# Clearing a stage's semaphores inside the next stage instead of between two barriers

### What does this kernel compute?

```python
x = x + _L0_xattn_ref(_layernorm(x), ctx_512, ...)   # causal, head size 16
x = x + _L0_ffn_ref(_layernorm(x), ...)              # best 1 of 8 experts, one matrix each
x = x + _L1_xattn_ref(_layernorm(x), ctx_512, ...)   # latent attention, rotated queries and keys
x = x + _L1_ffn_ref(_layernorm(x), ...)              # ternary weights, silu gate, 1024 hidden
x = x + _L2_xattn_ref(_layernorm(x), ctx_512, ...)   # latent attention, rotated keys
x = x + _L2_ffn_ref(_layernorm(x), ...)              # best 1 of 8 experts, 512 hidden, and a shared one
x = x + _L3_xattn_ref(_layernorm(x), ctx_512, ...)   # as layer 2
x = x + _L3_ffn_ref(_layernorm(x), ...)              # best 6 of 64 experts, 128 hidden, and a shared one
```

### Which lines change?

recycle() with its two barriers is gone. turn() emits no instruction: it puts the semaphores in use aside as dead, gives those that were dead before back to the allocator, and lets the next stage take new ones, so that two sets exist at a time. clear_dead() emits the clears, and it is called in SyncE's program of the next stage: after the loads of weight pairs 2 and 3 in latent_layer, after the loads of the second group in the scores of layer 1, and after the first stores and loads in routed_layer. A further turn() stands between the attention and the experts of layers 2 and 3. s_loaded, which is used across that point, becomes a semaphore of the whole program for each layer. The feed-forward in three bfloat16 parts is the same before and after.

```diff
--- before.py
+++ after.py
@@ -47,20 +47,25 @@
 class Semaphores:
 
 
+
     def __init__(self, nc):
-        self.nc, self.ctx, self.used = nc, ExitStack(), []
+        self.nc, self.ctx, self.used, self.dead = nc, ExitStack(), [], None
 
     def new(self, name):
         self.used.append(self.ctx.enter_context(self.nc.semaphore(name)))
         return self.used[-1]
 
-    def recycle(self):
-        self.nc.all_engine_barrier()
-        for s in self.used:
-            self.nc.sync.sem_clear(s)
-        self.nc.all_engine_barrier()
-        self.ctx.close()
-        self.used = []
+    def turn(self):
+        if self.dead:
+            self.dead[0].close()
+        self.dead = (self.ctx, self.used)
+        self.ctx, self.used = ExitStack(), []
+
+    def clear_dead(self):
+        if self.dead:
+            for s in self.dead[1]:
+                self.nc.sync.sem_clear(s)
+            self.dead = (self.dead[0], [])
 
 
 class Mem:
@@ -720,6 +725,7 @@
             def _(sp):
                 load_pair(sp, 2, more_loaded[0])
                 load_pair(sp, 3, more_loaded[1])
+                Mem.sems.clear_dead()
                 for j in range(4, HP):
                     sp.wait_ge(m_made, (j - 4) // 2 + 1)
                     sp.wait_ge(kr_made, (j - 4) // 2 + 1)
@@ -1514,6 +1520,8 @@
                     if g > 1:
                         sp.wait_ge(piece_made, (g - 2) * PIECES + 9)
                     sp.dma_start(wa[:, CW[4]:CW[5]], a["L1_wa"][g, :, CW[4]:CW[5]]).then_inc(qr_loaded, 16)
+                    if g == 1:
+                        Mem.sems.clear_dead()
 
             @block.tensor
             def _(pe):
@@ -2353,6 +2362,7 @@
         G.pairs = G.sb("pairs", [P, 2, 2048])
         G.pair_loaded = [G.ctx.enter_context(nc.semaphore(f"pair_loaded{s}")) for s in range(2)]
         G.pair_loads = 0
+        G.s_loaded = {L: G.ctx.enter_context(nc.semaphore(f"s_loaded{L}")) for L in (2, 3)}
 
         def load_pairs(L):
             for p in range(2):
@@ -2375,7 +2385,7 @@
             XT = w.sb("XT", [P, KC, TOK])
             F = FirstFold(w, G)
             layer0(nc, a, G, XT, F)
-            sems.recycle()
+            sems.turn()
             qw = w.sb("qw", [P, 12, BANK])
             with Mem(nc, "L1a") as m:
                 SC = m.sb("SC", [P, NT, NH, HL])
@@ -2384,11 +2394,11 @@
                 load_pairs(2)
                 attend_and_feed(nc, G, SC, F, XT, q16, 2)
         for L, E in ((2, 8), (3, 64)):
-            sems.recycle()
+            sems.turn()
             with Mem(nc, f"L{L}w") as w:
                 sw1 = w.sb("sw1", [P, 4, KC, 2, P] if L == 2 else [P, 4, KC, P])
                 sw2 = w.sb("sw2", [P, 4, D])
-                s_loaded = w.sem("s_loaded")
+                s_loaded = G.s_loaded[L]
                 XT = w.sb("XT", [P, KC, TOK])
                 xn = w.sb("xn", [P, NT, D])
                 val = w.sb("val", [P, NT, E])
```

### What did one profiled run look like?

How to read it: one execution, slowest core, us unless ns; L and a number is a source line. 1 busy time by engine, 2 the same in 40 slices (tenths; PEclk the granted TensorE clock), 3 DMA queues, 4 the chain that set the end, 5 groups by cost and what they waited for, 6 DMA issues and landing times. The chain is left out here.

```text
span 1130.2 us, 16447 instructions
## 1 busy us (share of the span) xinstructions
PE 913.7 (81%) x5434; PEld 578.5 (51%) x5434; DVE 606.3 (54%) x1308; ACT 361.8 (32%) x790; POOL 373.8 (33%) x450
## 2 busy tenths in 40 slices
PE   4799885999997678978899888982999886999500
PEld 2555542565654565645477453441547654777400
DVE  3878512676679653453675311112577485777533
ACT  2255541323321243532333311210323234565300
POOL 1135560222223373330043133003023304777276
PEclk9899995999999799986999998995999996999855
DMA  7000005211000100006000776754400096666343
GB/s 285 1 1 1 1 1 185 74 33 42 1 1 0 66 1 1 1 20 229 4 1 1 325 285 234 278 208 133 138 1 1 13 430 246 201 201 204 117 123 111
DMA packets 40497, 118.59 MB, mean 105 GB/s; under 512 B 7648, under 2 KB 25888, under 8 KB 37856
## 3 DMA queue, kind: packets, MB, share of 16 engines
q1 hardware_dynamic: 29024, 76.90, 18.8%
q0 software_dynamic: 7104, 19.41, 6.3%
q10 hardware_dynamic: 4288, 21.25, 4.8%
HBM read 102.32 MB, written 15.20 MB: 104 GB/s over the span
## 5 line engine op out<-in xcount | busy, mean ns | idle before, releaser
L1897 POOL DMA_INDIRECT g_pairs<-xd,moe_tok x80 | 77.9, 974 | 65.8 <-DVE moe_tok L2268 40.7
L1551 PE MATMUL fold_q_ps<-L1q_XT,L1q_M 128*128 128x512 f32 x192 | 94.1, 619 | 6.2 <-PEq L61 6.2
L1661 DVE TENSOR_TENSOR g_pairs<-fold_q_ps,L1q_tab 128x512 f32<-128x512 f32 x96 | 59.5, 681 | 31.3 <-PE fold_q_ps L1551 31.3
L2034 PE MATMUL moe_ps<-f_wb,moe_hT 128*64 x256 | 63.8, 379 | 1.1 <-ACT moe_hT L2159 0.8
L1702 POOL TENSOR_TENSOR fold_step<-fold_minus_q,fold_sc 128x512 bf16<-128x512 bf16 x12 | 13.9, 1154 | 142.9 <-DVE fold_minus_q L1683 142.9
L289 PE MATMUL L_u_ps<-L_wffn,L_fT 128*128 128x512 f32 x128 | 61.0, 611 | 0.0
L1903 POOL DMA_INDIRECT L3w_xn<-ys,moe_slot x48 | 45.5, 948 | 31.6 <-DMA ys<-g_pairs 17.3
L1551 PEld LDWEIGHTS fold_q_ps<-L1q_XT,L1q_M 128*128 128x128 f32 x192 | 35.4, 195 | 39.3 <-issue 39.0
L982 POOL TENSOR_TENSOR lat_E<-lat_E,lat_total 128x1024 f32<-128x1024 f32 x14 | 26.7, 1908 | 73.7 <-DVE lat_total L1022 73.7
L109 POOL TENSOR_TENSOR lat_sm<-lat_sm,g_power 128x1 f32<-128x1 f32 x32 | 6.5, 203 | 123.9 <-DVE lat_sm L104 123.9
L2016 PE MATMUL moe_ps<-f_wa,moe_xT 128*64 x96 | 45.8, 622 | 0.8 <-DMA moe_wa_second<-in_L_wa 0.8
(11 more groups left out here) (391 smaller groups left out, 2299.2 us busy)
## 6 DMA issues: line engine op xcount, KB each, us to landing
moe_wa_second<-in_L_wa SPq DMA_DIRECT2D x12, 1024.0 KB, 4.9
ys<-g_pairs SPq DMA_DIRECT2D x80, 128.0 KB
g_pairs<-in_L_wa SPq DMA_DIRECT2D x8, 768.0 KB, 6.3
lat_more<-in_L_wa SPq DMA_DIRECT2D x8, 768.0 KB, 6.6
L2w_XT<-in_L_wb SPq DMA_DIRECT2D x12, 512.0 KB, 5.7
f_wb<-in_L_wb ACTq DMA_DIRECT2D x1, 4096.0 KB, 36.5
fold_wa<-in_L_wa SPq DMA_DIRECT2D x3, 896.0 KB, 4.6
L_wffn<-in_L_w ACTq DMA_DIRECT2D x1, 2048.0 KB, 11.3
```

The lines of the kernel that those rows point to most:

```text
L1551: mm = nc.tensor.matmul(q_ps[:, n % 2, x, :], F.M[:, g % 2, ic, x, c * P:(c + 1) * P], XT[:, ic, half * BANK:(half + 1) * BANK], start=ic ...
L1661: return nc.vector.tensor_tensor(dst.rearrange("p (b t) -> p b t", b=2), q_ps[:, p, x, :].rearrange("p (b t) -> p b t", b=2), F.tab[:, c, ...
L1897: nc.gpsimd.indirect_dma_start(out=x[:, n % R, :], out_offset=None, in_=xd, in_offset=bass.IndirectOffsetOnAxis(ap=tok[:, n:n + 1], axis=0 ...
L2034: nc.tensor.matmul(y_ps[0:SUB, n % 2, 0:D], hT[:, n % 2, c, 0:SUB], wb[:, bass.ds(experts[n], 1), c, :].rearrange("p e o -> p (e o)"), sta ...
```

### How long did it take before?

| | |
|---|---|
| median of 3 runs | 1128.28 us (1128.01 to 1129.63) |
| the profiled execution | 1132.07 us, span 1130.2 us |
| mean granted TensorE clock | 0.905 |
| TensorE matmul (PE) | 913.7 us busy, 81% |
| TensorE weight load (PEld) | 578.5 us, 51% |
| VectorE (DVE) | 606.3 us, 54% |
| ScalarE (ACT) | 361.8 us, 32% |
| GpSimd (POOL) | 373.8 us, 33% |

### What was expected?

TensorE was taken to bound the kernel as a whole, but every engine stands still where the change acts. 1128.3 - 14.5 (pauses) - 1.0 (clock) = 1112.8 us, with a range from 1108.5 to 1117.0.

### Faster or slower?

New time over old: 0.9911, so faster.

| | before | after |
|---|---|---|
| median of 18 runs | 1127.29 us | 1118.20 us |
| lowest and highest | 1122.68 to 1133.04 | 1111.42 to 1125.70 |
| the profiled execution | 1132.07 us, span 1130.2 | 1116.17 us, span 1114.4 |
| mean granted TensorE clock in it | 0.905 | 0.919 |
| PE busy in it | 913.7 us | 906.2 us |

The change made the kernel faster by 0.9%, which is clear of the spread of the runs but less than 2%: the ratio after to before is 0.9911 (95% interval 0.9892 to 0.9930), which is 10.0 us of 1127.29, with 7.9 to 12.2 as bounds. The medians stand 9.1 us apart. The forecast was 1112.8 us with a range up to 1117.0. The direction was right, the median came out 5.4 us above the forecast, and the forecast gain of 15.5 us was too large by 5.5 to 6.4 us (the median of 3 runs from which it started was 1.0 us above the one of 18).

What follows compares the result with a forecast made beforehand.

Steps and rivals of the forecast that it cites:

- the pauses between the layers: At the three changes of layer, every engine stands still between barriers; removing this saves 5.0 + 3.7 + 5.8 = 14.5 us in full.
- Clears out of the way: Clears moved into the next stages, and the extra ones between attention and experts, hide in SyncE's waits; nothing added.
- The clock behind the shorter pause: At the start of layer 2, part of the slow-clock stretch may vanish with the pause cut; 1 us taken.
- the term for the stages: Inside the layers, outside the pauses: 1.0 us gained from the clock in layer 2, nothing added for the moved clears.
- The doubt that the forecast named: Whole span: without resting pauses, clock falls 0.905 to 0.89, TensorE's work stretches some 15 us, leaving 1128 us; slower 0.02.

### Why was the forecast right in its direction and too high in its gain?

**The main cause.** The forecast took 14.5 us off for the pauses between the layers. The kernel became faster because three pauses of the whole core are gone. In each of them all engines met, SyncE cleared 62, 53 and 79 semaphores one after another, and all engines met again. In the trace of before these stretches last 5.1, 3.6 and 5.9 us with no engine at work, and in the trace of after they are absent: 14.6 us. For the middle one the end of layer 1 and the start of layer 2 show it directly: VectorE's idle time before layer 2 fell from 4.13 to 0.54 us. So the pauses themselves were forecast to within 0.1 us. No run took away one pause alone, so the cause is read from the two traces and not isolated by a third kernel.

**Clears out of the way.** The forecast said that the clears would cost nothing once inside the next stage, since SyncE waits there anyway. In the trace of after that holds to within 0.4 us of one load. The 53 clears in the attention of layer 2 held one load of weights back by 0.4 us, because TensorE, at full clock, freed the slot sooner than before. TensorE didn't wait for that load, and the attention of layer 2 was 0.8 us shorter all the same. Whether the clears cost more in other runs is open.

**The clock behind the shorter pause.** The forecast took 1 us off because the clock in layer 2 would be low for a shorter time. In the trace the clock did so: in the first 10 us of the layer it was granted at 0.95 in place of 0.50, the higher level of 2.4 GHz nearly throughout, and the same 40 matmuls were busy 5.1 us in place of 8.9. Nearly all of that was lost at once to the weights, whose transfers kept the DMA engines 89% busy in both kernels and let TensorE go on 12.4 us after the start in place of 12.5. The attention of layer 2 gained 0.8 us in all, no more than stages differ between the two traces in either direction, so this bears out neither the 1 us nor its cause. The Trainium skill, page "TensorE: Matmul & The Clock Gate", section "What's actually happening", says that the clock gate has two levels and that an idle stretch takes it to the lower one. The traces agree: the granted clock was 0.50 behind TensorE's pause of 5.9 us before layer 2; the shorter pause of 2.3 us left it at 0.95.

**The step that failed.** The forecast took 14.5 us for the pauses and 1.0 us for the clock straight off the median, and put every other change in the time of the stages at nothing. The 18 timings give 9.1 us between the medians and 10.0 by the ratio, with 7.9 to 12.2 as bounds; 14.6 lies outside. So the term for the stages, a gain of 1.0 us in the forecast, was a loss: in the typical run of after the stages together took about 4.6 to 5.5 us more than in the typical run of before, although their code is the same but for the clears. That takes the pauses to last 14.6 us in every run of before, as they did in the one that was traced. The pair of profiled runs doesn't show that loss in its sum. There the stages changed by -2.3 to +1.8 us each and by -1.3 us in sum, and those two runs lie at different places in their spreads, 4.8 us above the median of before and 2.0 us below that of after. One stage of it was slower for a reason that can be seen: in the attention of layer 3 weights came 1.6 us later behind the start, although their loads were issued as early, and the clock rose later (0.66 in place of 0.82 in the second 10 us); the stage took 1.8 us more.

**What stays open.** Where those 5 us went is not settled. Two explanations are possible. In the first, the clock was at its low level longer in the typical run of after, or in places that cost more, than in that of before. It has for it that the time of the 18 runs of after goes with the granted clock (0.922 in the fastest, 0.910 in the slowest, 0.31 us of span for each us at the low level of 1.2 GHz). Against it, the mean clock in the trace of after is higher and not lower, 0.919 against 0.905, and that run was at the low level for 20 us less outside the pauses. By the 0.31 that is worth 6.2 us, but its stages were only 1.3 us shorter. The 5 us between are a hint of a loss that the clock's level doesn't explain, and no more, since the difference of two runs is uncertain by 3 us. If the first explanation is true, the runs of before had a median clock well above the 0.905 of the one on record: 1127.29 us less the 1.8 us by which a time exceeds its span and less the pauses is 1110.9 us of stages, and a straight line through the runs of after puts that at 175 us of low clock outside the pauses and, with the 14 us inside them, at a mean of about 0.916. That is an estimate from those runs. In the second explanation the clears inside the stages cost more than the 0.4 us of one load: in other runs, or by slowing transfers. The late weights in layer 3, which came while 43 clears ran, would fit with it, but the weights in layer 2 came on time beside 53 clears.

One kernel would tell them apart: the new one with the three pauses put back as well, clears and all, so that the clears inside the stages are in both. If it took about 10 us more than the new kernel, the missing pauses themselves would make the stages slower. If it took 14.6 us more, the cause would lie in the clears inside the stages. It was not tried. The stages of the typical run of after are slower; neither cause is shown.

**The doubt that the forecast named.** It feared that without the pauses the granted clock would fall from 0.905 to 0.89 over the span and take back the whole gain. The 18 runs of after had 0.908 to 0.923, so that did not happen.

**The range.** It ended at 1117.0, 4.2 us above the forecast, while the runs of one and the same kernel spread over 10.4 us before and 14.3 after. The three runs known then spread over only 1.6 us, and a range set by them was too narrow.

### What carries over to other kernels?

Clearing semaphores between two barriers stops every engine for as long as one engine needs for the clears, some 55 to 66 ns each here; a second set and clears inside the next stage took those pauses away in full, at the price of more live semaphores and, in one place, of a load that went out 0.4 us late. Of the 14.6 us of pauses, 9.1 to 10.0 us came back in the timings. When stages differ by 1 to 2 us between two traces and single runs by 10 to 14 us, as here, a sum read from one trace is good for the pause itself and not for the difference of the medians, and the range has to hold both spreads. Where a stage's first loads set its pace, as here in layer 2, a faster clock at its start is worth only what they leave of it.

### What did the runs show that was not expected?

- TensorE kept the higher clock level over a pause of 2.3 us before layer 2 (0.95 in the next 10 us) and had lost it behind one of 5.9 us (0.50). Before layer 1 the clock had already fallen ahead of the pause, 0.54 from 171.0 to 177.1 us of before with the engine busy 4.05 of 6.1 us, so there the shorter pause could not keep it. Before layer 3 TensorE is idle for 15.6 us even without the pause, and the clock was at 0.52 in the first 10 us.
- The same kernel after the change took between 1111.42 and 1125.70 us in 18 runs, 1.3% apart, on one core, with granted clocks of 0.908 to 0.923. The Trainium skill, page "TensorE: Matmul & The Clock Gate", section "What's actually happening", says that the monitor behind the gate runs on its own and doesn't restart with the kernel, so that the same code meets it at other points from run to run. The different places of the slow stretches in the two traces fit with that; no run here isolates it.
- A block's own end cost little: in after, before layer 3, VectorE waited 0.70 us between its last update of one layer and its first statistics of the next.
